# A shared feed-forward part formed turned, in small pieces, and a new order of POOL's scatters

### What does this kernel compute?

```python
x = x + xattn(layernorm(x), ctx, itok)      # 16 heads, latent keys, a window of 9 keys
x = x + attn(layernorm(x))                  # 16 heads of 16, causal within 64 rows
flat = layernorm(x).reshape(1024, 256)
logits = flat @ router_w
scores = softmax(logits)
_, topk_idx = top_k(logits + router_bias, 4)
...
g = silu(einsum('nd,edf->nef', flat, wg))
u = einsum('nd,edf->nef', flat, wu)
routed = einsum('ne,nef,efd->nd', comb, g * u, wd)
sg = silu(einsum('nd,sdh->nsh', flat, swg))  # shared: 2 x 256 hidden
su = einsum('nd,sdh->nsh', flat, swu)
shared = einsum('nsh,shd->nd', sg * su, swd)
return x + routed + shared
```

### What does the change do?

The shared part takes tiles in pairs. The weights are now the stationary operand and the tokens of two tiles the moving one, so the hidden values come out turned (hidden by token); the turning on TensorE, its copy on ScalarE and the buffer `hid` are gone. A tile's share is cut into half products (`g` gate, `u` up), SiLU (`f`), product (`h`), down product (`d`) and addition (`r`), which the lists put between the steps of the last two tiles. Six tiles (`E_PRE`) run before the experts instead of four. The choice of experts (`eid`) and the gates (`w`) are entries of the list too. On POOL the token scatter of a tile is step `("c", 1)` and its row scatter `("c", 2)`, taken one pass later: the token scatter stood at the end of a pass and now stands behind `("a", 0)`, the row scatter stood behind `("b", 3)` and now stands behind `("a", 3)`.

```diff
-ORDER = [..., ("a", 0), ("x", 3), ...
+ORDER = [..., ("a", 0), ("c", 1), ("x", 3), ...
...
+LAST_ORDER = [("y", 18), ("a", 0), ("c", 1), ("b", 1), ("b", 2), ("a", 0.5), ("a", 1), ("b", 3), ("a", 2), ("a", 3), ("c", 2), ("g", 0),
+              ("g", 1), ("u", 0), ("b", 4), ("b", 5), ("b", 6), ("a", 4), ("a", 4.5), ("g", 2), ("a", 4.6), ("u", 1),
+              ("f", 0), ("h", 0), ("f", 1), ("a", 4.7), ("a", 5), ("b", 6.5), ("h", 1), ("b", 7), ("b", 7.5),
+              ("d", 0), ("r", 0), ("a", 6), ("b", 9), ("f", 2)]
+END_ORDER = [("c", 1), ("b", 1), ("g", 3), ("b", 2), ("f", 3), ("u", 2), ("b", 3), ("c", 2), ("g", 4), ("b", 4), ("d", 1), ("b", 5),
+             ("h", 2), ("f", 4), ("r", 1), ("b", 6), ("u", 3), ("b", 6.5), ("b", 7), ("g", 5), ("h", 3), ("b", 7.5),
+             ("d", 2), ("f", 5), ("b", 9), ("r", 2), ("u", 4), ("h", 4), ("u", 5), ("h", 5), ("d", 3), ("d", 4),
+             ("r", 3), ("r", 4), ("w", 0), ("d", 5), ("r", 5), ("eid", 0), ("w", 1)]
+E_PRE = 6
...
             def r_rstd(t):
                 pool.wait_ge(S["r_pick"], PICKS * t + 3)
                 g.tensor_tensor(rstd[:, 2, 1:2], rstd[:, 2, 0:1], half_neg[:, :], ALU.pow).then_inc(S["r_rstd"], 1)
-                if is_last(t):
-                    r_scatter(NT - 2)
-                if not isinstance(t, int) or t > 0:
-                    r_rows(t - 1)
...
-                ("b", 9): lambda t: None if isinstance(t, int) and t == NT - 2 else r_scatter(t)})
+                ("c", 1): r_scatter, ("c", 2): r_rows})
+            r_scatter(NT - 1)
             r_rows(NT - 1)
...
+            def half_products(u, part):
+                v, k = u // 2, u % 2
...
+                pe.wait_ge(S["r_T"], 2 * (2 * v + 1) + 2)
+                done(pe, ("f_silu", "f_hid")[part], u - 2)
+                w = halves(shared)[part].rearrange("p (s c n) -> p s c n", s=NSH, c=DC)
+                for n in range(HS // P):
                     for c in range(DC):
+                        last = m.matmul(bank(2 * part + k)[:, 2 * P * n:2 * P * n + 2 * P], w[:, k, c, P * n:P * n + P],
+                                        xT[:, c, 2 * v:2 * v + 2, :], start=(c == 0), stop=(c == DC - 1))
+                last.then_inc(S[("f_g_pe", "f_u_pe")[part]], 1)
 
             def down_products(u):
+                v, i = u // 2, u % 2
+                done(pe, "f_hid", 2 * v + 1)
                 done(pe, "f_acc", u - 1)
...
-            def turn_hidden(u):
...
-            def e_beat(u):
-                up_products(u)
-                if u >= 2:
-                    down_products(u - 2)
-                if u >= 1:
-                    turn_hidden(u - 1)
...
-            e_beat(4)
-            e_beat(5)
-            combine(0)
-            e_beat(6)
-            combine(1)
-            e_beat(7)
-            combine(2)
-            combine(3)
-            shared_result(dve, v, 6)
-            combine(4)
-            combine(5)
-            shared_result(dve, v, 7)
-            combine(6)
-            combine(7)
+            for n in range(E_PRE, NT):
+                shared_hidden(dve, v, n)
+                combine(n - E_PRE)
+                if n % 2 == 1:
+                    shared_result(dve, v, n - 1)
+                    shared_result(dve, v, n)
+            for t in range(NT - E_PRE, NT):
+                combine(t)
```

More of the change, by code:

```diff
@@ L69 @@
 LATE = 8
-ORDER = [("x", 1), ("y", 18), ("b", 1), ("x", 2), ("a", 0), ("x", 3), ("b", 2), ("x", 4), ("a", 0.5),
+ORDER = [("x", 1), ("y", 18), ("b", 1), ("x", 2), ("a", 0), ("c", 1), ("x", 3), ("b", 2), ("x", 4), ("a", 0.5),
          ("x", 5), ("x", 6), ("x", 6.5), ("x", 7), ("x", 7.5), ("a", 1), ("b", 3), ("x", 8), ("a", 2), ("s", 0),
[1 row of a table removed]
[1 row of a table added]
          ("b", 6), ("a", 4), ("a", 4.5), ("x", 12.5), ("x", 12), ("s", 3), ("a", 4.6), ("x", 14),
@@ L82 @@
          ("x", 15), ("b", 9), ("a", 6), ("x", 17)]
[L83 to L90, removed]
+LAST_ORDER = [("y", 18), ("a", 0), ("c", 1), ("b", 1), ("b", 2), ("a", 0.5), ("a", 1), ("b", 3), ("a", 2), ("a", 3), ("c", 2), ("g", 0),
[3 rows of a table added]
+END_ORDER = [("c", 1), ("b", 1), ("g", 3), ("b", 2), ("f", 3), ("u", 2), ("b", 3), ("c", 2), ("g", 4), ("b", 4), ("d", 1), ("b", 5),
[3 rows of a table added]
+E_PRE = 6
+TAIL_STEPS = ("g", "u", "f", "h", "d", "r", "eid", "w")
 PICKS = 12
@@ L200, in build @@
         silu = sb("silu", [P, 2, 512])
-        hid = sb("hid", [P, 2, 512])
-        hidT = sb("hidT", [P, 2, 512])
+        hidT = sb("hidT", [P, 2, 4, 2 * P])
         GW = 512 * DC
@@ L270, in build @@
             r_pick r_slot r_rank_pe r_rstd r_T_pe r_T r_l_pe""".split()
-        names += ["f_gu_pe", "f_silu", "f_hid", "f_hT_pe", "f_hT", "f_y_pe", "f_acc", "q_xT_pe", "q_xT",
+        names += ["f_g_pe", "f_silu", "f_u_pe", "f_hid", "f_y_pe", "f_acc", "q_xT_pe", "q_xT",
                   "q_up_pe", "q_silu", "q_hid", "q_hT_pe", "q_hT", "q_down_pe", "q_y", "combined"]
@@ L307, in build, with interleave @@
         block = stack.enter_context(nc.Block())
[L310 to L314, removed]
+        def interleave(steps, t_x, t_a, t_b, t_c):
+            tiles = {"x": t_x, "y": t_a, "a": t_a, "b": t_b, "c": t_c}
+            for kind, what in (ORDER if t_x is not None else LAST_ORDER if t_a is not None else END_ORDER):
+                if kind in TAIL_STEPS:
+                    if kind in steps:
                         steps[kind](what)
@@ L322, in run_tiles @@
         def run_tiles(eng, steps):
-            interleave(steps, 0, None, None)
-            interleave(steps, 1, 0, None)
-            interleave(steps, 2, 1, 0)
+            interleave(steps, 0, None, None, None)
+            interleave(steps, 1, 0, None, None)
+            interleave(steps, 2, 1, 0, None)
             with eng.Fori(3, NT) as t:
-                interleave(steps, t, t - 1, t - 2)
-            interleave(steps, None, NT - 1, NT - 2)
-            interleave(steps, None, None, NT - 1)
+                interleave(steps, t, t - 1, t - 2, t - 3)
+            interleave(steps, None, NT - 1, NT - 2, NT - 3)
+            interleave(steps, None, None, NT - 1, NT - 2)
         def is_last(t):
@@ L342, in shared_hidden @@
         def shared_hidden(eng, ops, u):
-            k = u % 2
+            v, k = u // 2, u % 2
             done(eng, "f_silu", u)
-            done(eng, "f_hT_pe", u - 2)
-            done(eng, "f_hid", u - 1)
-            ops.tensor_tensor(hid[:, k, :], silu[:, k, :], bank(2), ALU.mult).then_inc(S["f_hid"], 1)
+            done(eng, "f_u_pe", u)
+            done(eng, "f_y_pe", 2 * (v - 2) + 1)
+            ops.tensor_tensor(hidT[:, v % 2, 2 * k:2 * k + 2, :],
+                              silu[:, k, :].rearrange("p (n q) -> p n q", n=2),
+                              bank(2 + k).rearrange("p (n q) -> p n q", n=2), ALU.mult).then_inc(S["f_hid"], 1)
         def shared_result(eng, ops, u):
             done(eng, "f_y_pe", u)
-            done(eng, "f_acc", u - 1)
-            ops.tensor_tensor(x_sb[:, u, :], x_sb[:, u, :], bank(3)[:, 0:D],
+            ops.tensor_tensor(x_sb[:, u, :], x_sb[:, u, :], bank(4)[:, (u % 2) * D:(u % 2 + 1) * D],
                               ALU.add).then_inc(S["f_acc"], 1)
@@ L911, in r_slots, with link, over_e, less_top @@
                 v.tensor_copy(slot_now[:, :], slot_f[:, :]).then_inc(S["r_slot"], 1)
-            def e_beat(u):
-                shared_hidden(dve, v, u)
-                if u >= 2:
-                    shared_result(dve, v, u - 2)
+            steps = [0]
+            def link(ins):
+                steps[0] += 1
+                ins.then_inc(route, 1)
+                dve.wait_ge(route, steps[0])
+            def over_e(a):
+                return a.unsqueeze(2).to_broadcast([P, NT, E])
+            def less_top(_):
+                link(v.tensor_reduce(row_s[:, 0, :], logit[:, :, :], AX.X, ALU.max))
+                link(v.tensor_tensor(logit[:, :, :], logit[:, :, :], over_e(row_s[:, 0, :]), ALU.subtract))
+                assert steps[0] == SUB_STEPS, steps
+            def gates(_):
+                dve.wait_ge(route_ex, 1)
+                link(v.tensor_tensor(comb[:, :, :], chosen[:, :, :], logit[:, :, :], ALU.mult))
+                link(v.tensor_reduce(row_s[:, 1, :], comb[:, :, :], AX.X, ALU.add))
+                link(v.reciprocal(row_s[:, 2, :], row_s[:, 1, :]))
+                link(v.tensor_tensor(comb[:, :, :], comb[:, :, :], over_e(row_s[:, 2, :]), ALU.mult))
+                for j in range(TOPK):
+                    link(v.tensor_tensor(picked[:, :, :], is_all[:, :, j, :], comb[:, :, :], ALU.mult))
+                    link(v.tensor_reduce(gate_j[:, j, :], picked[:, :, :], AX.X, ALU.add))
+                assert steps[0] == GATE_STEPS, steps
+            def chosen_experts(_):
+                dve.wait_ge(eid_pe, 1)
+                v.tensor_copy(eid_i[:, :], bank(5)[0:1, 0:P]).then_inc(eid_ready, 1)
             run_tiles(dve, {
```

(77 more changed lines are left out.)

### What did one profiled run look like?

One profiled execution on the slowest core, in us unless ns is written; L12 is line 12 of the kernel. 1 busy time (PEld: TensorE's weight loads), 2 busy tenths in 40 slices (PEclk: granted clock), 3 DMA queues, 4 the chain that ended last, 5 costly groups with the idle time before them and its releaser, 6 DMA issues.

```text
span 516.6 us, 9583 instructions
## 1 busy us (share of the span) xinstructions
PE 439.3 (85%) x3427; PEld 346.1 (67%) x3427; DVE 322.2 (62%) x910; ACT 142.0 (27%) x247; POOL 173.7 (34%) x240
## 2 busy tenths in 40 slices
PE   1997999998998999999999997774959977777992
PEld 1656778687687688688688786552558866666551
DVE  1297267579678778778688687356665533336167
ACT  1022134243153243342332341330312312221110
POOL 3000020030450540541532423603633766666600
PEclk9999799999999998998998999885879989999998
DMA  8901980000100100102500001605355999980074
GB/s 263 333 2 43 405 348 1 22 1 9 54 2 20 41 0 20 41 0 93 211 0 20 20 0 48 237 1 175 142 179 190 389 380 383 391 306 5 6 259 143
DMA packets 44175, 66.94 MB, mean 130 GB/s; under 512 B 6841, under 2 KB 38729, under 8 KB 43120
## 3 DMA queue, kind: packets, MB, share of 16 engines
q1 hardware_dynamic: 37376, 57.58, 31.6%
q0 software_dynamic: 5632, 8.43, 4.7%
q10 hardware_dynamic: 1136, 0.51, 0.4%
HBM read 48.62 MB, written 22.07 MB: 137 GB/s over the span
## 4 chain that ended last, share of the span: by engine, by line
issue 36%; PE 19%; POOL 19%; DVE 9%; SPq 8%; DMA 6%; ACT 1%; POOLq 1%; ACTq 0%; DVEq 0%
SPq L418 6%; POOL expert_tokens L559 6%; POOL row_of_slot L568 5%; PE ps L1155 4%; POOL pool_c L530 3%; DVE x_sb L992 2%; POOL token_results L587 2%; DMA w_kr_sb<-in_w_kr_dram 2%; DMA xpT<-expert_tokens 2%; PE ps L1485 2%; PE ps L1159 2%; PE ps L1300 2%; PE ps L1283 2%; PE ps L1261 1%; DVE x_max L725 1%
## 5 line engine op out<-in xcount | busy, mean ns | idle before, releaser
L587 POOL DMA_INDIRECT token_results<-QN,row_u x32 | 31.5, 986 | 30.4 <-DVE QN L978 21.4
L557 POOL TENSOR_TENSOR held_p<-half_neg 128x1 f32<-128x1 f32 x8 | 1.5, 191 | 107.9 <-DVE slot_now L911 107.9
L1283 PE MATMUL ps<-kv_nat,xpT 128*128 128x65 f32 x256 | 34.4, 292 | 3.0 <-DVE xpT L734 3.0
L568 POOL DMA_INDIRECT row_of_slot<-row_now,slot_now x32 | 33.9, 1060 | 8.6 <-issue 8.6
L1283 PEld LDWEIGHTS ps<-kv_nat,xpT 128*128 128x128 f32 x256 | 33.0, 209 | 4.3 <-issue 4.3
L1261 PEld LDWEIGHTS ps<-KK,QT 128*128 128x128 f32 x256 | 32.9, 192 | 1.7 <-issue 0.8
L1261 PE MATMUL ps<-KK,QT 128*128 128x128 f32 x256 | 34.0, 276 | 0.0
L1300 PE MATMUL ps<-pool_a,OT 128*128 128x256 f32 x128 | 30.7, 394 | 2.7 <-ACT OT L1064 2.7
L1407 PE MATMUL ps<-big,xT 128*128 128x512 f32 x64 | 31.1, 631 | 2.2 <-issue 1.6
L725 DVE TENSOR_REDUCE x_max<-ps 128x8 f32<-128x1024 f32 x16 | 19.5, 1218 | 20.9 <-PE ps L1264 20.9
L559 POOL DMA_INDIRECT expert_tokens<-rn,slot_now x28 | 27.5, 983 | 7.9 <-issue 7.1
(11 more groups left out here) (251 smaller groups left out, 1035.7 us busy)
## 6 DMA issues: line engine op xcount, KB each, us to landing
expert_tokens<-big SPq DMA_DIRECT2D x8, 1024.0 KB, 10.4
big<-in_experts_dram SPq DMA_DIRECT2D x4, 1536.0 KB
xpT<-expert_tokens SPq DMA_DIRECT2D x8, 512.0 KB, 8.6
pool_a<-in_experts_dram SPq DMA_DIRECT2D x16, 192.0 KB
pool_b<-in_experts_dram SPq DMA_DIRECT2D x16, 192.0 KB
big<-in_experts_dram SPq DMA_DIRECT2D x16, 192.0 KB
ctx_sb<-in_ctx_dram SPq DMA_DIRECT2D x8, 256.0 KB, 2.7
big<-in_w_o_dram SPq DMA_DIRECT2D x1, 2048.0 KB, 15.1
```

Of the source, the lines that this page charges most:

```text
L568: g.indirect_dma_start(out=row_table, out_offset=bass.IndirectOffsetOnAxis(ap=slot_now[:, j:j + 1], axis=0), in_=row_now[:, j:j + 1], in_o ...
L587: g.indirect_dma_start(out=y_rows, out_offset=bass.IndirectOffsetOnAxis(ap=row_u[:, u:u + 1], axis=0), in_=y_blk[k][:, j * D:(j + 1) * D], ...
L1283: last = m.matmul(bank(k)[:, h * w:(h + 1) * w], xpT[:, b, 4 * n + h, :], kv_nat[:, b, :], start=True, stop=True)
```

### How fast was the old version?

| what | value |
|---|---|
| time, median of 3 runs | 521.27 us (520.69 to 524.32) |
| profiled execution: its time, its span | 518.37 us, 516.6 us |
| busy: PE, DVE, ACT, POOL | 439.3, 322.2, 142.0, 173.7 us |
| 350 to 370 us: PE busy, granted TensorE clock | 12.35 us, 0.60 of full speed |
| 490 to 517 us: PE busy, DVE busy | 15.27 us, 17.85 us |

### What was expected?

The prediction took a chain to bound the kernel: last tile's routing, its token scatter, VectorE's final combining. From 521.3 us, -0.5 (loop), +3 (last tile's routing) and -1 (end) gave 522.8 us, range 517.5 to 527.5.

### What happened to the run time?

New time over old: 1.0113, so slower.

| | kernel before | changed kernel |
|---|---|---|
| time, median (lowest to highest), runs | 521.09 us (514.34 to 524.41), 20 | 524.91 us (519.41 to 528.64), 20 |
| ratio to before, 95% interval | | 1.0113 [1.0071, 1.0155] |
| profiled execution: its time, its span | 518.37 us, 516.6 us | 528.64 us, 526.2 us |
| busy: PE, DVE, ACT, POOL | 439.3, 322.2, 142.0, 173.7 us | 436.6, 322.8, 137.0, 174.2 us |

The change made the kernel slower: by 3.8 us (0.7%) by the medians of all 20 runs, by 5.9 us (1.1%) by the ratio. Every ratio in this document leaves out the runs more than 1.5% above the fastest run of their own kernel, here 9 of the 20 before and 2 of the 20 after, which is why the ratio is larger than that of the two medians (1.007). Whether the change stays within 1% is therefore not settled.

What follows compares the result with a forecast made beforehand.

Steps and rivals of the forecast that it cites:

- the likeliest case: Whole kernel: 522.8 us, no change by the 1% bound; chance 0.62 within 1%, 0.16 faster, 0.22 slower.
- a chain through the last tile's routing: Whole kernel: last tile's routing, its token scatter and VectorE's final combining bound the time, not an engine's total.
- The loop was to gain 0 to 1 us: In the loop: moving scatters behind POOL's square root, which held VectorE for 0.71 us, gains about 0 to 1 us.
- The root's delay at the last tile: Last tile's routing: scatters go first, so the square root starts at about 359.7 instead of 355.97, 3.7 us later.
- the pieces of shared work in this stretch: Last tile's routing, up to its last slots: shared-work pieces add perhaps 1 us to the chain.
- way to end slower: Last down products find PE's clock at the lower level and shared pieces hold last tile's steps 3 us more: 528 us.
- Fewer table loads and no turned copies: Ahead of the last tile's routing stretch: these give back about 1.5 us.
- At the end the forecast counted -1 us: Final combining: a 0.69 us product and about 1.5 us of results and stalls leave VectorE's queue; net -1 us.
- the two last down products of the shared part: At the end: they run one after the other, each behind the other's addition; one such product took 1.74 us.

### Why the time stayed in the range, and rose more than the likeliest case

The main cause, outright: in the last pass POOL issues four token scatters of the tile before, about 1.27 us apart, ahead of the last tile's inverse square root (the root). The kernel before had a rule for this pass, the lines with `is_last` in `r_rstd`, that put these scatters behind the root; the new lists dropped it. Counted from the moment at which the slots of the tile before stand ready, the root started after 1.40 us in the kernel before and after 5.59 us in the changed kernel, with VectorE idle for 4.96 us. With the root put back ahead of the scatters, and nothing else altered, the kernel took 518.37 us beside 518.32 us of the kernel before (ratio 0.9974 [0.9927, 1.0021]); with POOL's new order alone, and the shared part as it was, it took 524.35 us (1.0123 [1.0057, 1.0188]). The whole change measured 1.0113, beside a kernel before of 521.09 us. With the root put back, the rest of the change nets to nothing that can be measured.

The Trainium skill, page "DMA: Bandwidth & Descriptors", section "SWDGE vs HWDGE vs iDMA", says that for DMAs issued from GpSimd the engine's own cores compute the descriptors. The trace agrees in so far as POOL is busy for 0.96 to 1.10 us with each scatter issue, and the root behind four of them started 4.80 us after the first (356.48 to 361.28); what POOL does in that time the trace does not show.

Point by point, against a forecast of 522.8 us (517.5 to 527.5), 1.5 us above the 521.3 us of the kernel before and no change by the 1% bound, and a measured 524.91 us:

- That a chain through the last tile's routing bounds the kernel, and not an engine's total, was right: PE's busy time fell by 2.7 us, and the time rose.
- The loop was to gain 0 to 1 us from the earlier root there. VectorE's 0.71 us wait did go, and from the third tile's leaving the cross attention to the last one's, the kernel with POOL's new order alone took 187.52 us against 188.07. That is 0.55 us less, inside the forecast, and next to nothing.
- The root's delay at the last tile was forecast as 3.7 us and measured 4.19: the mechanism was right, and the size short because the first scatter starts 0.79 us after the slots stand ready, where 0.2 was counted.
- The step that failed first is "the pieces of shared work in this stretch add perhaps 1 us to the chain". From root to last slots the changed kernel took 2.04 us more (14.78 us against 12.74). With the root ahead of the scatters, and all pieces in their places, it took 12.71 us, so the pieces cost nothing there by themselves; with the same wait but the shared part in its old form it took 12.36 us, so the wait costs nothing more there by itself. Both together do: the wait for the root let TensorE idle, its granted clock fell to 0.50, and a down product in front of the router product took 3.62 us instead of 1.89. One wait was paid twice, and the sum had it once. Moving that product away helped by 0.92 us only, for the next piece ran at the lower clock as well. The forecast's way to end slower had the pieces hold these steps by 3 us more; that came true in part, by 1 us more, and by way of the clock.
- Fewer table loads and no turned copies ahead of this stretch were to give back about 1.5 us. The stretch from the last tile's leaving the cross attention to the slots of the tile before it got 0.80 us shorter, from about 2.7 us gained and 1.9 us lost. The loss was not in the sum: there too the scatters are issued later, and the norm that overwrites their single buffer waits until they have landed. Whether the gain comes from table loads and copies no run shows.
- The sum held nothing between the last slots and the combining; there 1.30 us came on top. Of these 0.85 us lie between the first scatter of the last tile and the first turning of tokens: 11.61 us (377.02 to 388.63) against 10.76 (369.68 to 380.44). Why is open; with the root put back, the whole stretch was still 0.83 us longer than before.
- At the end the forecast counted -1 us and measured +0.94. It saw the two last down products of the shared part one behind the other, and named the lower clock as a way to end slower, but left it out of the sum, and it came true: TensorE had been without work for 10.29 us, the granted clock was 0.50 from 504 to 508 us, and the first of the two products took 3.78 us, the second, at 0.99, 1.97. This is the change's own, not the scatters': with the root put back these products took 3.76 and 1.97 us. With products and additions all done before the results land, the stretch shrank from 22.57 to 17.45 us.

The Trainium skill, page "TensorE: Matmul & The Clock Gate", section "Part 1: The HAM clock gate", has TensorE's clock set by how busy it has been of late, with a lower level of 1.2 GHz for an idle engine. The trace agrees: in the changed kernel TensorE was busy for 0.33 us in 358 to 362 us, and 0.50 was granted in 362 to 366 us.

So 7.7 us of the 9.6 us between the two profiles are put down to the change: -0.80 + 4.19 + 2.04 + 1.30 + 0.94. The ratio puts the loss at 5.9 us (1.13% of 521.09), 3.7 to 8.1 us by its interval, and the medians of all runs at 3.8 us. The forecast said 1.5 us: the place and the sign at the last tile were right, its second price and the end were not. That the median still fell into the range was in part luck: 521.09 and the 7.7 us of the profiles would make 528.8 us, past its upper end. Where the 2 to 4 us between the profiles and the times lie is open; one profile of each kernel can't tell.

### What carries over to other kernels?

Where an engine takes its steps in the listed order, look at what stands behind a batch of DMA issues: a 0.58 us root behind four scatters held the whole chain for 4.2 us. The same reorder freed a root in the loop, where its wait was worth next to nothing, and blocked one in the last pass, where the chain hung on it. Price such a wait a second time if TensorE idles through it and a large product stands in the chain behind it: that product took 3.62 us instead of 1.89. Without such a product the same wait was paid once. And put additions that must come anyway before the data that the last stage waits for, not between its steps.

### What was not expected of the hardware?

- Filling TensorE's gaps went with a higher clock: from 358 to 362 us TensorE was busy for 1.12 us in the kernel before and for 3.34 us in the changed kernel with the root put back, and from 362 to 366 us the granted clock was 0.50 and 1.00. From root to last slots the two took 12.74 and 12.71 us, though a down product of 1.89 us stands in that chain in the second; the router product behind it took 0.55 us instead of 1.12. That the clock is what pays for the piece is a reading of these rows, not tried by itself.
- Scatters landed late while large loads ran: in the changed kernel the fourth scatter of a tile was issued at 327.63, and the norm that waits for it started 5.81 us later, at 333.44; two weight loads of 1.5 MB had been issued at 321.48 and 321.89, and the DMA engines were full (share 1.06 to 1.07) from 324 to 332 us. In the kernel before it was 7.67 us (321.92 to 329.59), with the loads issued at 319.55 and 319.96. At the last tile, in the kernel before, with a DMA share of 0.21 to 0.33 from 370 to 374 us, about 2.4 us passed from the last scatter's issue (373.50) to the load that waits for it (375.91). That the loads hold the scatters back fits these rows; no run took the loads away.
